# LSTM steps on one core: recurrent products of the second half split into two PSUM banks by pairs of gates, and fp32 matmuls on the whole array instead of in four column groups

**Profiler page.** How to read it: one execution, slowest core, us unless ns; L and a number is a source line. 1 busy time by engine, 2 the same in 40 slices (tenths; PEclk the granted TensorE clock), 3 DMA queues, 4 the chain that set the end, 5 groups by cost and what they waited for, 6 DMA issues and landing times. The chain is left out here.

```text
span 2567.4 us, 168783 instructions
## 1 busy us (share of the span) xinstructions
PE 2348.8 (91%) x78569; PEld 2063.0 (80%) x78569; DVE 1915.0 (75%) x8168; ACT 536.3 (21%) x2115; POOL 41.7 (2%) x28
## 2 busy tenths in 40 slices
PE   4779999999999999999999999999999999999997
PEld 2358888888888888888888888888888888888886
DVE  1127777778877777877777788777777887777776
ACT  1212222222222222222222222222222222222221
POOL 1400000000000000000000000000000000000000
PEclk9989999999999999999999999999999999999999
DMA  8940000000000000000000000000000000000000
GB/s 257 331 134 5 13 12 13 13 13 8 9 13 13 13 13 13 10 7 13 13 13 13 13 11 6 12 13 13 13 13 13 7 10 13 13 13 13 8 8 7
DMA packets 55832, 72.91 MB, mean 28 GB/s; under 512 B 11396, under 2 KB 44368, under 8 KB 54104
## 3 DMA queue, kind: packets, MB, share of 16 engines
q1 hardware_dynamic: 50056, 51.44, 6.4%
q10 hardware_dynamic: 4304, 6.47, 1.0%
q0 software_dynamic: 768, 4.20, 0.6%
HBM read 53.69 MB, written 8.39 MB: 24 GB/s over the span
## 5 line engine op out<-in xcount | busy, mean ns | idle before, releaser
L550 PE MATMUL ps_rec<-wh_parts,h_sb 128*32 128x256 bf16 x49152 | 1464.5, 274 | 137.0 <-DVE h_sb L769 131.8
L550 PEld LDWEIGHTS ps_rec<-wh_parts,h_sb 128*32 128x32 bf16 x49152 | 1222.6, 97 | 370.7 <-DVE h_sb L769 324.3
L738 DVE STREAM_TRANSPOSE xw<-ps_rec 128x256 f32<-128x256 f32 x1024 | 469.1, 458 | 261.9 <-PE ps_rec L550 228.3
L393 ACT ACTIVATE gates<-w_sb 128x64 f32<-128x64 f32 x1024 | 264.6, 258 | 1393.4 <-DVE w_sb L743 1335.4
L489 PE MATMUL ps_prep<-pool_region,wx_sb 128*32 128x128 f32 x16384 | 497.6, 273 | 1.3 <-DVE pool_region L724 0.9
L489 PEld LDWEIGHTS ps_prep<-pool_region,wx_sb 128*32 128x32 f32 x16384 | 450.5, 110 | 3.5 <-issue 1.7
L743 DVE TENSOR_REDUCE w_sb<-xw 128x64 f32<-128x256 f32 x1024 | 427.1, 417 | 17.6
L396 ACT ACTIVATE w_sb<-gates 128x16 f32<-128x16 f32 x1024 | 222.8, 218 | 515.6 <-DVE gates L755 515.6
L760 DVE SCALAR_TENSOR_TENSOR h_sb<-gates,w_sb 128x16 f32<-128x16 f32 x1024 | 198.3, 194 | 145.0 <-ACT w_sb L396 145.0
L765 DVE TENSOR_TENSOR h_sb<-h_sb 128x16 f32<-128x16 f32 x1024 | 197.1, 192 | 34.9
L769 DVE TENSOR_TENSOR h_sb<-h_sb 128x16 f32<-128x16 f32 x1024 | 190.4, 186 | 17.4
(11 more groups left out here) (96 smaller groups left out, 560.7 us busy)
## 6 DMA issues: line engine op xcount, KB each, us to landing
w_sb<-in_L_cond_W_dram SPq DMA_DIRECT2D x16, 2048.0 KB, 24.2
x_sb<-in_x_dram SPq DMA_DIRECT2D x512, 16.0 KB
out_dram<-w_sb SPq DMA_DIRECT2D x512, 16.0 KB
xw<-in_L_cond_Wh_dram POOLq DMA_DIRECT2D x8, 256.0 KB, 7.7
xw<-in_L_cond_Wh_dram ACTq DMA_DIRECT2D x8, 256.0 KB, 7.6
xw<-in_L_cond_Wx_dram POOLq DMA_DIRECT2D x8, 256.0 KB, 9.7
xw<-in_L_cond_Wx_dram ACTq DMA_DIRECT2D x8, 256.0 KB, 9.5
pool_region<-in_L_cond_W_dram SPq DMA_DIRECT2D x1, 1024.0 KB, 9.9
```

The lines of the kernel that those rows point to most:

```text
L393: nc.scalar.activation(gates[nh][:, 0:GATES * HG], inputs[nh], ACT.Tanh, scale=0.5).then_inc(gates_done[nh], 1)
L550: last = nc_mm(ps_rec[nh][GROUP * j:GROUP * j + GROUP, 0:GATES * HU], h_bits[:, c, :, 1], rhs[:, :, u0:u0 + HU], start=(first and w == 0), ...
L738: nc.vector.transpose(xw[par][:, nh, :, :, s:s + LEAD], ps_rec[nh][:, 0:GATES * HU]).then_inc(turn_done[nh], 1)
```

**Starting point.**

- time, median of 3 runs: 2568.53 us (2567.22 to 2568.69)
- the profiled execution: 2569.33 us, span 2567.4 us
- PE busy: 2348.8 us (91%), 78569 instructions
- PEld busy: 2063.0 us (80%)
- DVE busy: 1915.0 us (75%), 8168 instructions
- ACT busy: 536.3 us (21%)
- granted TensorE clock: 0.994 of 2.4 GHz
- L738, turn of a bank, 128x256: x1024, mean 458 ns
- L711, turn of an output tile, 128x512: 700 ns in the stretch read
- L550, recurrent matmul, 128x256 bf16: x49152, mean 274 ns, its weight load 97 ns

**Reference program.**

```python
# layer 0, per sequence b; a1, b1, a2, b2 come from the conditioning vector
u = x @ a2                      # rank 8
mid = gelu(x @ base_down + u @ b2.T)
v = mid @ b1
x1 = 2 * x + mid @ base_up.T + v @ a1.T

# layer 1
xW = x1 @ Wx + b
def step(h, c, xw_t):           # 512 times, one behind another
    a = xw_t + h @ Wh           # [8, 2048]: gates i, f, o, g of 512 each
    i, f, o, g = sigmoid(a_i), sigmoid(a_f), sigmoid(a_o), tanh(a_g)
    c = f * c + i * g
    h = o * tanh(c)
out = x1 + hs
```

**Modification.** For the second half of the hidden units the recurrent products are done by pairs of gates: each pair has matmuls of 128 moving columns instead of 256, a PSUM bank of its own (the second one is a bank that is free during the loop) and a semaphore, and VectorE turns each pair with an instruction of its own. The reduce behind them stays one. The first half stays as it was. The helper that split each fp32 matmul into four column groups is gone, and these matmuls are done by one instruction with all 128 stationary columns.

```diff
+        ps_rec1 = ps_rec[1], ps_ada[1]
...
-        rec_mm = [sem(f"rec_mm{i}") for i in pair]
+        rec_mm = sem("rec_mm")
+        rec1_mm = [sem(f"rec1_mm{i}") for i in pair]
...
-            def by_columns(dst, weights, rhs, start, stop):
-
-                for g in range(NG):
-                    cols = slice(GROUP * g, GROUP * g + GROUP)
-                    last = nc_mm(dst[cols], weights[:, cols], rhs, start=start, stop=stop, tile_position=(0, GROUP * g))
-                return last
...
                 if c < KC:
-                    return by_columns(dst, weights[:, c, cols], rhs[:, c], start=(c == 0 and not (together and l)), stop=False)
+                    return nc_mm(dst, weights[:, c, cols], rhs[:, c], start=(c == 0 and not (together and l)), stop=False)
...
-                        last = by_columns(ps_prep[piece % 2][:, h * TOK:h * TOK + TOK], wx_sb[:, c, col:col + P],
+                        last = nc_mm(ps_prep[piece % 2][:, h * TOK:h * TOK + TOK], wx_sb[:, c, col:col + P],
                                      x1_t[par][:, c], start=(c == 0), stop=(c == KC - 1))
...
-                def products(c, nh, first=False, final=False):
+                def columns(w, c, nh, j, gates):
+                    u0 = P * j + HU * nh
+                    return wh_parts[:, w, c].rearrange("p (g c) -> p g c", g=GATES)[:, gates, u0:u0 + HU]
+
+                def products(c, first=False, final=False):
                     for w in range(PARTS):
-                        rhs = wh_parts[:, w, c].rearrange("p (g c) -> p g c", g=GATES)
                         for j in range(NG):
-                            u0 = P * j + HU * nh
-                            last = nc_mm(ps_rec[nh][GROUP * j:GROUP * j + GROUP, 0:GATES * HU],
-                                         h_bits[:, c, :, 1], rhs[:, :, u0:u0 + HU],
-                                         start=(first and w == 0), stop=(final and w == PARTS - 1),
-                                         tile_position=(0, GROUP * j))
+                            last = nc_mm(ps_rec[0][GROUP * j:GROUP * j + GROUP, 0:GATES * HU], h_bits[:, c, :, 1],
+                                         columns(w, c, 0, j, slice(0, GATES)), start=(first and w == 0),
+                                         stop=(final and w == PARTS - 1), tile_position=(0, GROUP * j))
                     return last
 
+                def pair_products(c, i, first=False, final=False):
+
+                    for w in range(PARTS):
+                        for j in range(NG):
+                            last = nc_mm(ps_rec1[i][GROUP * j:GROUP * j + GROUP, 0:2 * HU], h_bits[:, c, :, 1],
+                                         columns(w, c, 1, j, slice(2 * i, 2 * i + 2)), start=(first and w == 0),
+                                         stop=(final and w == PARTS - 1), tile_position=(0, GROUP * j))
+                    return last
+
                 pe.wait_ge(h_ready[0], t + 1)
-                products(0, 1, first=True)
-                products(0, 0, first=True)
-                products(1, 0)
+                for i in pair:
+                    pair_products(0, i, first=True)
+                products(0, first=True)
+                products(1)
                 pe.wait_ge(h_ready[1], t + 1)
-                products(2, 0)
-                products(3, 0, final=True).then_inc(rec_mm[0], 1)
-                products(2, 1)
-                products(3, 1)
-                products(1, 1, final=True).then_inc(rec_mm[1], 1)
+                products(2)
+                products(3, final=True).then_inc(rec_mm, 1)
+                for i in pair:
+                    pair_products(2, i)
+                    pair_products(3, i)
+                    pair_products(1, i, final=True).then_inc(rec1_mm[i], 1)
...
-            def turn_half(t, s, par, nh):
-                dve.wait_ge(rec_mm[nh], t + 1)
-                nc.vector.transpose(xw[par][:, nh, :, :, s:s + LEAD], ps_rec[nh][:, 0:GATES * HU]).then_inc(turn_done[nh], 1)
+            def turn_half(t, s, par):
+                dve.wait_ge(rec_mm, t + 1)
+                nc.vector.transpose(xw[par][:, 0, :, :, s:s + LEAD], ps_rec[0][:, 0:GATES * HU]).then_inc(turn_done[0], 1)
+
+            def turn_pair(t, s, par, i):
+                dve.wait_ge(rec1_mm[i], t + 1)
+                nc.vector.transpose(xw[par][:, 1, 2 * HC * i:2 * HC * i + 2 * HC, :, s:s + LEAD],
+                                    ps_rec1[i][:, 0:2 * HU]).then_inc(turn_done[1], 1)
...
-                dve.wait_ge(turn_done[nh], t + 1)
+                dve.wait_ge(turn_done[nh], (nh + 1) * (t + 1))
...
-                turn_half(t, s, par, 0)
+                turn_half(t, s, par)
                 gate_inputs(t, s, par, 0)
-                turn_half(t, s, par, 1)
+                turn_pair(t, s, par, 0)
+                turn_pair(t, s, par, 1)
                 products(t, 0)
```

More of the change, by code:

```diff
@@ L500, in low_rank_matmul @@
                 if c < KC:
-                    return by_columns(dst, weights[:, c, cols], rhs[:, c], start=(c == 0 and not (together and l)), stop=False)
+                    return nc_mm(dst, weights[:, c, cols], rhs[:, c], start=(c == 0 and not (together and l)), stop=False)
                 if l == 0:
                     pe.wait_ge(prep_taken, rank_taken)
-                return by_columns(dst, rank_weights[:, cols], rank_rhs, start=False,
+                return nc_mm(dst, rank_weights[:, cols], rank_rhs, start=False,
                              stop=(l == KC - 1 or not together))
@@ L513, in prep @@
                             pe.wait_ge(x_turned, m16 + 16)
-                        last = by_columns(ps_rank[:, 0:TOK], rank_columns(2, i), x_t[:, i], start=(i == 0), stop=(i == KC - 1))
+                        last = nc_mm(ps_rank[:, 0:TOK], rank_columns(2, i), x_t[:, i], start=(i == 0), stop=(i == KC - 1))
                     elif unit == "mid":
@@ L519, in prep @@
                             pe.wait_ge(prep_taken, m16 + TAKEN["mid"])
-                        last = by_columns(ps_rank[:, 0:TOK], rank_columns(1, i), mid_t[:, i], start=(i == 0), stop=(i == KC - 1))
+                        last = nc_mm(ps_rank[:, 0:TOK], rank_columns(1, i), mid_t[:, i], start=(i == 0), stop=(i == KC - 1))
                     elif unit == "x1":
```

**Forecast.** Each of the 512 steps was taken as a loop through TensorE and VectorE; minus 0.14, plus 0.13 to 0.14 and plus 0 to 0.01 us about cancel, giving 2567 us, range 2535 to 2640.

**Effect.** The edit cost 2.1% of the run time.

The changed kernel takes 2621.36 us (median of 4 runs, 2619.53 to 2627.7) against 2567.88 us of the kernel before beside it. The ratio is 1.0214, with a 95% interval of 1.0195 to 1.0234: 2.1% slower, where no change was forecast.

What follows compares the result with a forecast made beforehand.

Steps and rivals of the forecast that it cites:

- the sum: All terms of a step added: minus 0.02 to plus 0.02 us, ten microseconds of the run either way.
- slower: Outcome that the changed kernel takes longer than before: chance 0.38, against faster 0.36 and same 0.26.
- TensorE's delay of the second half's turn goes: VectorE's second-half turn waits about 0.14 us for TensorE; freeing the first pair's bank earlier removes it: minus 0.14 us.
- The second turn costs 0.13 to 0.14 us: On VectorE, two turns of 128 columns cost 0.52 us against 0.38 for one: plus 0.13 to 0.14 us.
- takes half as long with 128 columns as with 256: TensorE's second-half packs: 128 columns take half of 0.11 us, with 12 more packs; plus 0 to 0.01 us a step.
- The strongest way to slower: Weight loads of 97 ns hold TensorE's 128-column packs: about 1.0 us more a step, 3080 us; slower in all 0.38.
- fp32 matmuls on the whole array change nothing: TensorE's slot behind the products: about 0.11 us an instruction, as four tiled ones; 0.26 us idle behind; no change.

**Why the prediction was wrong.**

The forecast was 2567 us, no change. Measured were 2621.4 us, a ratio of 1.0214 (1.0195 to 1.0234). The main cause is one that the sum did not have at all: **TensorE runs out of instructions.** The narrower matmuls make it use them faster than they are fetched, and this costs about 71 of the 97 us that were added (some 3 of the 71 are ordinary scatter, judged by a run without such stops); 44 us were gained, and without the stops the kernel would be about 20 us faster than before. The measured time does lie in the stated range of 2535 to 2640 us, and slower had the largest chance, 0.38. But the room on that side was meant for weight loads that hold the narrow matmuls, which did not happen, so this is luck.

**The cause, with its numbers.** Instructions for TensorE come in pieces of 16 KB, 256 instructions (10.45 MB in 638 transfers). The changed kernel stops for up to 1.5 us in the middle of a row of matmuls that wait for nothing, 108 times between matmuls of one line, and every one of these gaps stands at a matmul number with the same rest by 128, which is the edge of a piece (a matmul and its weight load are two instructions). A piece that was waited for is used 2.6 us after its transfer began, and the next transfer begins 1.15 us after that, so a run of pieces goes at 3.7 us each (mean 3.71 over 768 edges with such a gap, in a kernel with 400 instructions a step). The page on the runtime in the Trainium skill (Runtime: NRT & Kernel Launch, section Instruction fetch mechanics) says that the engines' instructions are refilled in 16 KiB blocks of 256 and that crossing a block's edge is mostly hidden. The size agrees with the trace (16 KB a transfer); the hiding held in the kernel before (2 gaps, 0.6 us) and not in the changed one.

Behind each step's recurrent products TensorE does a slot of 6 to 8 fp32 matmuls, 7 on average: 112 instructions in four column groups, 28 on the whole array. At 3.71 us a piece, a step can't on average be shorter than its instructions allow. These floors are worked out as instructions / 256 x 3.71:

| kernel | instructions a step, products + rest | floor us | mean step us |
|---|---|---|---|
| before | 192 + 112 = 304 | 4.41 | 4.65 |
| changed | 288 + 28 = 316 | 4.58 | 4.749 (4.556 undisturbed) |
| whole-array fp32 alone | 192 + 28 = 220 | 3.19 | 4.66 |
| changed, a third of the narrow matmuls left out | 224 + 28 = 252 | 3.65 | 4.57 |
| pairs alone | 288 + 112 = 400 | 5.80 | 5.76 |
| before, with 48 matmuls of 8 columns added | 304 + 96 = 400 | 5.80 | 5.75 |

The means of the last two lie a little under their floors because their last 16 steps have fewer instructions in the slot. The changed kernel's floor is at its undisturbed step, so nothing is to spare, and its 288 instructions of products come in about 2.75 us, so a piece that falls into them is used up before the next is there. The trace bears this out: of the 143 edges that fall between the 118th of a step's 144 recurrent matmuls and the eighth record of the slot behind them 108 have a gap, of the 486 others none. What is lost so isn't made up, and the mean lies above both.

**What shows it.** With the pairs kept and the fp32 matmuls back in column groups the kernel took 3135.4 us, with gaps in front of every kind of matmul. With no pair, no second turn and no whole-array matmul, but 96 nearly empty instructions a step added to the kernel before, it took 3133.5 us: the same count, the same time. With a third of the narrow matmuls left out of the changed kernel it took 2526.8 us and had no gap at an edge.

**Point by point.**

- *TensorE's delay of the second half's turn goes, minus 0.14 us a step.* Right: VectorE's turn (the transpose of what TensorE made) starts 0.34 us behind the start of the reduce ahead of it, where it was 0.49.
- *The second turn costs 0.13 to 0.14 us, so that the two cancel.* Too dear. It was estimated from turns of 512 and 256 columns, but two turns of 128 hold VectorE for 0.43 us where one of 256 held it for 0.38: 0.05 us. `products` still starts 0.08 us before the last turn's end, as behind the one turn, so VectorE's queue still sets it; ScalarE's gates are over just 0.05 us ahead, where it was 0.16. The balance is minus 0.086 us a step, 44 us of the run, and not nothing.
- *A pack, four matmuls side by side in the column groups, takes half as long with 128 columns as with 256.* Right: 36 matmuls take 0.67 us, of which the last one's own time is 0.22, so there are 8 intervals of about 0.055 us.
- *The strongest way to slower is that the weight loads hold these packs, 3080 us.* This did not happen: at 0.055 us a pack, loads of 0.097 us didn't hold them. The count of instructions held TensorE, which the sum never took. With the fp32 matmuls left in column groups it cost about as much as this rival (3135 us), by another mechanism.
- *fp32 matmuls on the whole array change nothing, for they take as long and TensorE has 0.26 us idle behind them.* Wrong by about 26 us beside the pairs. The 0.26 us stood behind a slot of 7 matmuls; behind a slot of 8 the kernel before had 0.04 us. A slot of 8 takes 1.98 us (1344.42 to 1346.40), where 16 packs of column groups take about 16 x 0.109 = 1.74 us. Its last matmul is still in the array when the state is ready, and the first one starts about 0.1 us later behind the products than a tiled one (it overlaps their tail by 0.07 us, a tiled one by 0.17). At the other end the next products overlap it by 0.07 us, and a tiled slot by 0.18 where they follow at once. The prediction took a throughput (0.11 us each) and left out both ends. By themselves, on the kernel before, the whole-array matmuls cost 6.8 us (ratio 1.0024): 0.08 us in each of the four steps in 16 behind a slot of 8, which take 4.72 us. Beside the pairs these steps take nearly the same, 4.73 to 4.81 us, but the others only 4.556, so they are 0.17 to 0.25 us longer. The page on tiling in the Trainium skill (TensorEngine Tiling (Array Packing), Key Properties) says that a change of tiling mode drains TensorE, and the smaller overlap at both ends agrees; no run here takes the switch apart from the longer weight loads of 128 columns.
- The pairs and the whole array belong together all the same. The move to the whole array takes 84 instructions from a step, and without it the pairs cost 570 us.

The account between the two profiled executions: 44 us from the shorter step and 2 before the loop won, 26 lost in the long slots and 71 in the gaps, 51 us in all. The 71 is what is left of the steps' excess; the gaps that can be told for certain in the trace, inside one line and over 0.25 us, are 73.5 us, counted from start to start, of which a part would have passed anyway. That the piece is late because only one is fetched at a time is read from the times of transfers and edges, and wasn't tried by itself.

**What to carry to other kernels.**

Count TensorE's instructions as well as its columns: every matmul brings a weight load, and here they came at 256 in 3.7 us, about 69 a microsecond. Splitting matmuls into column groups or into narrower columns multiplies the count at equal work; four groups of 128 columns ask for 8 instructions in 0.055 us, 145 a microsecond, so such a stretch must be short and stand beside slow ones. "issue" (idle time in which the engine waited for nothing that the profile shows) in front of matmuls in the middle of a row, at numbers that are a multiple of 128 apart, is how it looks in a profile. The time from one transfer of instructions (queue q8 of the profile) to the next was 3.8 us in the median in the kernel before, which already tells how near the limit is.

**What was not expected of the hardware.**

- The instruction supply of TensorE: pieces of 256 instructions, one on its way at a time, used 2.6 us after the transfer's start although the transfer itself takes 1.1 us, while the DMA engines are otherwise idle. The limit is sharp: 400 instructions a step gave the same median of 3.745 us from edge to edge in two kernels, one with pairs and one without.
- Two turns of 128x128 cost VectorE only 0.05 us more than one of 128x256.
- 48 matmuls of 8 columns in four column groups took 0.47 us, 0.04 us a pack, against 0.055 us for 128 columns: a sixteenth of the columns made a pack only 0.015 us shorter.
